# Plain fp32 operands in place of rounded halves and remainders in a kernel's first attention stage

## What was changed

All products of phase_a take fp32 operands as they are: the two operands of product2 are the 128 and the 64 rows. The fp32r halves and the remainders of the weights, of the convolution's output, of the pooled activations, of the DFT's first result and of three packed transposes are gone, and with them VectorE's subtractions; ScalarE still copies the packed transposes and the first DFT's result out of PSUM, while the convolution's output and the pooled activations are read where they are. The weights come with two DMAs into their tiles, behind the first two input tiles on the same queue, with no staging and no barrier. The first tap of the next tile now waits for the pointwise product, which reads the accumulator itself.

```diff
+def product2(nc, out, act, act_cols, w, w_cols, act_moves, start, stop):
+
+
+    last = None
+    for part, rows in enumerate((slice(0, P), slice(0, D2))):
+        x = act[rows, part, act_cols]
+        y = w[rows, part, w_cols]
+        lhs, rhs = (y, x) if act_moves else (x, y)
+        last = nc.tensor.matmul(out, lhs, rhs, start=start and part == 0, stop=stop and part == 1,
+                                skip_group_check=True)
+    return last
...
+def pack(nc, ps, b0, pk, sig):
+    nc.scalar.copy(pk[:, 0, :], ps[:, b0, :]).then_inc(sig.sem, 1)
+    nc.scalar.copy(pk[0:D2, 1, :], ps[0:D2, b0 + 1, :]).then_inc(sig.sem, 1)
...
-        W = sb("W", [P, 2, 2, A_TOT], F32R)
-        CS = sb("CS", [P, 2, 2, P], F32R)
+        W = sb("W", [P, 2, A_TOT])
+        CS = sb("CS", [P, 2, P])
-        split_weights(nc, stack, "aw", [
-            (io["a_w"].rearrange("p a n -> p (a n)"),
-             W[:, 0].rearrange("p a n -> p (a n)"), W[:, 1].rearrange("p a n -> p (a n)")),
-            (io["dft_t"], CS[:, 0].rearrange("p a n -> p (a n)"), CS[:, 1].rearrange("p a n -> p (a n)"))])
...
-        cv = two("cv", [P, 2 * (NB + NB // 2) * CONV_T], F32R)
-        pk = two("pk", [P, 3, N], F32R)
+        pk = two("pk", [P, 2, N])
+        pq = two("pq", [P, NG, 2 * KP])
...
+            for u in range(2):
+                sp.dma_start(xin[u][:, :, :], io["x"][u]).then_inc(loaded[u].sem, 16)
+            sp.dma_start(W[:, :, :], io["a_w"]).then_inc(weights, 16)
+            sp.dma_start(CS[:, :, :], io["dft_t"].rearrange("p (a n) -> p a n", a=2)).then_inc(weights, 16)
...
-            def conv_lows(it, u):
-                for c, (c0, c1) in enumerate(((0, NC), (NC, NC + NC // 2))):
-                    dve.wait_ge(conv_h.sem, conv_h.now(it, u, c + 1))
-                    nc.vector.tensor_tensor(cv[u][:, NC * 3 // 2 + c0:NC * 3 // 2 + c1], acc[u][:, c0:c1],
-                                            cv[u][:, c0:c1].bitcast(F32), ALU.subtract).then_inc(conv_l.sem, 1)
...
-                for u in range(2):
-                    dve.wait_ge(hp_h.sem, hp_h.now(it, u, 1))
-                    nc.vector.tensor_tensor(pk[u][:, 1, :], mx[u][:, 0].rearrange("p b s -> p (b s)"),
-                                            pk[u][:, 0, :].bitcast(F32), ALU.subtract).then_inc(hp_l.sem, 1)
-                    dve.wait_ge(hp_h.sem, hp_h.now(it, u, 2))
-                    nc.vector.tensor_tensor(pk[u][D2:P, 2, :], mx[u][0:D2, 1].rearrange("p b s -> p (b s)"),
-                                            pk[u][0:D2, 2, :].bitcast(F32), ALU.subtract).then_inc(hp_l.sem, 1)
                 fill(1)
-                for u in range(2):
-                    dve.wait_ge(pq_h.sem, pq_h.now(it, u))
-                    nc.vector.tensor_tensor(split4(pq[u][1]), dft_out(u, 0), split4(pq[u][0].bitcast(F32)),
-                                            ALU.subtract).then_inc(pq_l.sem, 1)
                 fill(1)
...
-                for u in range(2):
-                    dve.wait_ge(t1.sem, t1.now(it, u))
-                    pack_low(nc, dve, ps, 4 * u, pk[u], p1h, p1l, it, u)
...
-                    conv_lows(it + 1, u)
...
-            def conv_highs(it, u):
-                for c, (c0, c1) in enumerate(((0, NC), (NC, NC + NC // 2))):
-                    act.wait_ge(conv.sem, conv.now(it, u, 2 * (TAPS - 2) + c + 1))
-                    nc.scalar.copy(cv[u][:, c0:c1], acc[u][:, c0:c1]).then_inc(conv_h.sem, 1)
...
-                    act.wait_ge(conv_l.sem, conv_l.now(it, u))
+                for u in range(2):
+                    act.wait_ge(pw_done.sem, pw_done.now(it, u))
...
-                    pe.wait_ge(conv_h.sem, conv_h.now(it, u))
-                    pe.wait_ge(conv_l.sem, conv_l.now(it, u))
+                    pe.wait_ge(conv.sem, conv.now(it, u))
                     pe.wait_ge(router.biased.sem, router.biased.last(it, u))
-                    hi, lo, m = 0, NC * 3 // 2, NC // 2
+                    m = NC // 2
                     for c in range(2):
                         for h in range(2):
                             out = ps[:, 4 * u + 2 * c + h, 0:m]
                             w = w_at("pw", c * P, P)
-                            xh, xl = cv[u][:, hi + h * m:hi + (h + 1) * m], cv[u][:, lo + h * m:lo + (h + 1) * m]
-                            nc.tensor.matmul(out, W[:, 0, 0, w], xh, start=True, stop=False)
-                            nc.tensor.matmul(out, W[:, 1, 0, w], xh, start=False, stop=False)
-                            nc.tensor.matmul(out, W[:, 0, 0, w], xl, start=False, stop=False)
                             r = slice(64 * h, 64 * h + 64)
-                            xh, xl = cv[u][r, hi + NC:hi + NC + m], cv[u][r, lo + NC:lo + NC + m]
-                            nc.tensor.matmul(out, W[r, 0, 1, w], xh, start=False, stop=False)
-                            nc.tensor.matmul(out, W[r, 1, 1, w], xh, start=False, stop=False)
-                            last = nc.tensor.matmul(out, W[r, 0, 1, w], xl, start=False, stop=True)
+                            nc.tensor.matmul(out, W[:, 0, w], acc[u][:, h * m:(h + 1) * m], start=True, stop=False)
+                            last = nc.tensor.matmul(out, W[r, 1, w], acc[u][r, NC:NC + m], start=False, stop=True)
                     last.then_inc(pw_done.sem, 1)
 
                 for u in range(2):
-                    pe.wait_ge(hp_h.sem, hp_h.now(it, u))
-                    pe.wait_ge(hp_l.sem, hp_l.now(it, u))
+                    pe.wait_ge(act_r.sem, act_r.now(it, u))
                     for g in range(NG):
-                        last = product5(nc, ps[:, 4 * u + g // 2, (g % 2) * 256:(g % 2) * 256 + 2 * KP], pk[u],
+                        last = product2(nc, ps[:, 4 * u + g // 2, (g % 2) * 256:(g % 2) * 256 + 2 * KP],
+                                        mx[u][:, :, :, :].rearrange("p c b s -> p c (b s)"),
                                         slice(g * P, (g + 1) * P), W, w_at("fft"), False, True, True)
...
-                            nc.tensor.matmul(out, CS[:, 0, c, :], pq[u][0][:, g, cc], start=True, stop=False)
-                            nc.tensor.matmul(out, CS[:, 1, c, :], pq[u][0][:, g, cc], start=False, stop=False)
-                            last = nc.tensor.matmul(out, CS[:, 0, c, :], pq[u][1][:, g, cc], start=False, stop=True)
+                            last = nc.tensor.matmul(out, CS[:, c, :], pq[u][:, g, cc], start=True, stop=True)
...
-                    pe.wait_ge(p1h.sem, p1h.now(it, u))
-                    pe.wait_ge(p1l.sem, p1l.now(it, u))
+                    pe.wait_ge(p1.sem, p1.now(it, u))
                     for c in range(2):
-                        last = product5(nc, ps[:, 4 * u + 2 + c, :], pk[u], slice(0, N), W, w_at("q", c * P, P), True, True, True)
+                        last = product2(nc, ps[:, 4 * u + 2 + c, :], pk[u], slice(0, N), W, w_at("q", c * P, P), True, True, True)
...
```

More of the change, by code:

```diff
@@ L394, in phase_a @@
         loaded, consts = dma("loaded"), stack.new("a_consts")
-        setup = stack.new("a_setup")
+        setup, weights = stack.new("a_setup"), stack.new("a_weights")
         identity = stack.new("a_identity")
-        conv0, conv, conv_h, conv_l = sig("conv0", 2), sig("conv", 2 * (TAPS - 1)), sig("convh", 2), sig("convl", 2)
+        conv0, conv = sig("conv0", 2), sig("conv", 2 * (TAPS - 1))
         pw_done, pooled, act_r = sig("pwdone"), sig("pooled", 2), sig("relu", 2)
-        hp_h, hp_l = sig("hph", 2), sig("hpl", 2)
-        ftd, pq_h, pq_l = sig("ftd"), sig("pqh"), sig("pql")
+        ftd, pq_up = sig("ftd"), sig("pqup")
         fts, bs_up, y_ready = sig("fts"), sig("bsup"), sig("y", 2)
@@ L403, in phase_a @@
         s2, m2, v2, r2, n1 = sig("s2", 4), sig("m2", 4), sig("v2"), sig("r2"), sig("n1", 4)
-        t1, p1h, p1l = sig("t1"), sig("p1h", 2), sig("p1l", 2)
+        t1, p1 = sig("t1"), sig("p1", 2)
         q_ps, q_up, k_ps, v_ps, v_up = sig("qps"), sig("qup", 2), sig("kps"), sig("vps"), sig("vup")
@@ L408, in phase_a @@
         ptt, pta, ptv, pv, rd, at = sig4("ptt"), sig4("pta", 2), sig4("ptv"), sig4("pv"), sig4("rd"), sig4("at")
-        t2, p2h, p2l = sig("t2"), sig("p2h", 2), sig("p2l", 2)
+        t2, p2 = sig("t2"), sig("p2", 2)
         hbias, pr, h1 = sig("hbias"), sig("pr"), sig("h1")
         s3, m3, pl3, n2, base, tt = sig("s3", 4), sig("m3", 4), sig("pl3", 6), sig("n2", 4), sig("base"), sig("tt", 4)
-        t3, p3h, p3l = sig("t3"), sig("p3h", 2), sig("p3l", 2)
+        t3, p3 = sig("t3"), sig("p3", 2)
         gt, xh, xl = sig("gt"), sig("xh", 2), sig("xl", 2, credit=True)
@@ L423, in phase_a @@
             sb(f"sm{u}", [P, 2 * PAIRS * P]) for u in range(2)]]
-        pqn = NG * 2 * KP
-        pq = [[c[:, hl * pqn:(hl + 1) * pqn].rearrange("p (g n) -> p g n", g=NG) for hl in range(2)] for c in cv]
         def dft_out(u, b0):
@@ L441, in _ @@
             sp.dma_start(mask[:, :], io["a_mask"]).then_inc(consts, 16)
+            for u in range(2):
```

(61 more changed lines are left out.)

## The computation

```python
def _L0_tok_ref(x, w_dw, b_dw, w_pw, b_pw, gamma, beta):
    h = jnp.transpose(x, (0, 2, 1))
    h = jax.lax.conv_general_dilated(h, w_dw, window_strides=(1,), padding='SAME', dimension_numbers=('NCH', 'OIH', 'NCH'), feature_group_count=d) + b_dw[None, :, None]
    h = jnp.einsum('od,bds->bos', w_pw[:, :, 0], h) + b_pw[None, :, None]
    h = jax.nn.relu(h)
    h = jax.lax.reduce_window(h, -jnp.inf, jax.lax.max, (1, 1, 2), (1, 1, 2), 'VALID')
    h = jnp.transpose(h, (0, 2, 1))
    y = jnp.real(jnp.fft.fft2(h))
    ...
    return (y - mu) * jax.lax.rsqrt(var + EPS) * gamma + beta

h = _L0_tok_ref(...)
h = h + _L0_attn_ref(_layernorm(h, axis=-1), ...)    # 12 heads of 16, causal softmax
h = h + _L0_ffn_ref(_layernorm(h, axis=-1), ...)     # 16 experts, 4 chosen
h = h + _L1_attn_ref(_layernorm(h, axis=-1), ...)
h = h + _L1_ffn_ref(_layernorm(h, axis=-1), ...)
```

## Where the time went without the edit

| what | value |
|---|---|
| time, median of 3 runs | 4605.01 us |
| the profiled execution's span | 4610.8 us |
| mean granted TensorE clock | 0.729 of 2.4 GHz |
| VectorE busy over the span | 3033.7 us (66%) |
| TensorE matmuls busy over the span | 2836.8 us (62%) |
| start of the first pointwise matmul | 43.8 us |

### Its profile

How to read it: one execution, slowest core, us unless ns; L and a number is a source line. 1 busy time by engine, 2 the same in 40 slices (tenths; PEclk the granted TensorE clock), 3 DMA queues, 4 the chain that set the end, 5 groups by cost and what they waited for, 6 DMA issues and landing times. The chain is left out here.

```text
span 4610.8 us, 64268 instructions
## 1 busy us (share of the span) xinstructions
PE 2836.8 (62%) x17186; PEld 2300.1 (50%) x17187; DVE 3033.7 (66%) x6792; ACT 1194.8 (26%) x2560; POOL 1680.2 (36%) x1823
## 2 busy tenths in 40 slices
PE   4656666665639699999942535353343525256999
PEld 3545555554525477777731424243342415145888
DVE  5676676667679766666648685868677786755222
ACT  2222222222220244344421222222222122122333
POOL 1221232123250344444433434343443434344443
PEclk8676666667655799999975756676665656566999
DMA  1100000000030233333320202020101101042221
GB/s 47 37 0 36 36 25 11 36 36 7 29 111 6 58 95 97 96 95 97 93 87 3 56 0 55 0 55 9 46 19 36 34 21 48 7 61 73 67 67 46
DMA packets 137307, 211.54 MB, mean 46 GB/s; under 512 B 33655, under 2 KB 99465, under 8 KB 137192
## 3 DMA queue, kind: packets, MB, share of 16 engines
q0 software_dynamic: 39168, 101.51, 8.5%
q1 hardware_dynamic: 98024, 108.92, 7.7%
HBM read 143.43 MB, written 71.63 MB: 47 GB/s over the span
## 5 line engine op out<-in xcount | busy, mean ns | idle before, releaser
L1239 POOL DMA_INDIRECT b_sb_X<-rows_b,b_sb_own x264 | 329.9, 1250 | 237.8 <-POOL b_sb_own L1236 223.5
L2118 PE MATMUL c_ps<-c_sb_W,c_sb_yh 128*128 128x192 f32 (+1 forms) x256 | 82.6, 416 | 494.0 <-DVE c_sb_yl L1939 494.0
L1734 POOL DMA_INDIRECT c_sb_e<-slot_rows,c_sb_ownslots x288 | 329.7, 1145 | 101.0 <-issue 84.9
L229 PE MATMUL c_ps<-c_sb_ident,c_sb_nb 128*128 128x128 f32 x192 | 49.0, 405 | 459.1 <-DVE c_sb_nb L222 362.4
L1344 PE MATMUL b_ps<-b_sb_W,b_sb_xk 128*128 x1320 | 300.8, 358 | 36.5 <-DVE b_sb_pick L1317 35.6
L2118 PEld LDWEIGHTS c_ps<-c_sb_W,c_sb_yh 128*128 128x128 f32 (+1 forms) x256 | 55.1, 268 | 516.9 <-issue 512.8
L125 PE MATMUL c_ps<-c_sb_pk,c_sb_W 128*128 128x512 f32 x960 | 276.3, 440 | 14.0 <-DVE c_sb_pk L245 14.0
L229 PEld LDWEIGHTS c_ps<-c_sb_ident,c_sb_nb 128*128 128x128 f32 x192 | 33.2, 206 | 467.3 <-DVE c_sb_nb L222 368.8
L550 DVE SCALAR_TENSOR_TENSOR a_sb_acc<-a_sb_xin,a_sb_cols,a_sb_acc 128x992 f32<-128x992 f32 x216 | 244.9, 1179 | 12.4 <-ACT a_sb_acc L709 11.9
L1344 PEld LDWEIGHTS b_ps<-b_sb_W,b_sb_xk 128*128 128x128 f32 x1320 | 216.7, 189 | 65.6 <-issue 43.8
L1513 DVE TENSOR_TENSOR d_sb_hl<-d_ps,d_sb_hh 128x768 fp32r<-128x768 f32 x66 | 63.2, 957 | 271.8 <-ACT d_sb_hh L1496 271.8
(11 more groups left out here) (388 smaller groups left out, 8814.1 us busy)
## 6 DMA issues: line engine op xcount, KB each, us to landing
slot_rows<-b_sb_y SPq DMA_DIRECT2D x264, 96.0 KB, 1.6
a_sb_xin<-x SPq DMA_DIRECT2D x18, 780.0 KB, 6.2
rows_b<-a_sb_xs SPq DMA_DIRECT2D x16, 768.0 KB, 3.7
bw_stage<-b_w SPq DMA_DIRECT2D x36, 256.0 KB, 2.9
base<-a_sb_hb SPq DMA_DIRECT2D x16, 384.0 KB, 2.3
c_sb_hb<-base SPq DMA_DIRECT2D x16, 384.0 KB, 7.8
rows_d<-c_sb_hb SPq DMA_DIRECT2D x16, 384.0 KB, 2.8
rows_d<-c_sb_yh SPq DMA_DIRECT2D x16, 384.0 KB, 2.5
```

The lines of the kernel that those rows point to most:

```text
L229: nc.tensor.transpose(ps[:, b0, g * P:(g + 1) * P], src[:, g, 0:P], ident[:, :])
L1239: nc.gpsimd.indirect_dma_start(X[j][:, :, :].rearrange("p a n -> p (a n)").bitcast(F32), None, io["rows_b"], bass.IndirectOffsetOnAxis(own ...
L1734: nc.gpsimd.indirect_dma_start(ye[u][r], None, io["slot_rows"], bass.IndirectOffsetOnAxis(own_slots[u][:, r:r + 1], 0), bounds_check=P * B ...
L2118: last = nc.tensor.matmul(out, a, b, start=n == 0, stop=n == 5)
```

## On the chip

New time over old: 1.0335, so slower.

The changed kernel takes 4763.17 us (median of four runs, 4758.07 to 4764.73) against 4602.08 us for the kernel before in the same comparison: ratio 1.0335, 95% interval 1.0309 to 1.036. The prediction was 4570 us, with a range to 4725 us.

A forecast was written before the change was run, and what follows sets the result against it. TensorE was taken as the longest single piece of a chain alternating with VectorE, ScalarE and GpSimd. Products +2, +4, +1, waits -5, -4 an iteration: -15 over eight; once -20; giving 4570 us, range 4385 to 4725.

The forecast's parts named there:

- Two records a matmul, two cycles a column: Plain fp32 products of the first attention stage: each matmul becomes two records, two cycles a column taken as likelier than one.
- The favourable rival: Plain fp32 records take one cycle a column: pointwise product falls by 11 us, the sum by about 26 an iteration, 4375 us.
- The products' terms, +2, +4, +1 and 0 us an iteration: TensorE per iteration: pointwise +2, Q and K +4, V and projection +1 together, the two DFT products roughly unchanged.
- The DFT products "cancel roughly": The two DFT products, with 8 and 16 records fewer, come out about even per iteration.
- What comes back: Waits per iteration: remainders ahead of the router and the gate's operands -5, the DFT's wait for packed remainders -4.
- The prologue's -20 us: Once, at the start: no staged weights (10 us), and the pointwise product starts after the first tile's half of the taps.
- The way to slower: Plain fp32 lets the granted clock fall to 0.50 in Q, K, V and projection, doubling their 24 us an iteration: 4760 us.

## Looking back

### Why the prediction was wrong

The kernel got slower, from 4602 to 4763 us, where 4570 us was forecast. The main cause: the plain fp32 products take 226 us more on TensorE over the eight iterations of the stage (519 us before, 745 after: pointwise +53.0, DFT over the width +64.6, over the tokens +4.2, Q and K +49.5, V and projection +60.1, gate -5.2), and only 63 us of waits and 20 us of prologue come back. (A record is one TensorE matmul in the profile; each plain fp32 matmul written shows as two.) What makes them dear, beyond their columns, is a price that every plain fp32 record pays: 103 ns at 2.4 GHz and 153 ns at 1.2 GHz, measured by cutting Q and K, and in another run the pointwise product, into four times as many records with the same columns. The load of the record's 128 columns of weights is part of it: with Q and K in weight blocks of 64 columns a record took 24.5 ns less. What the rest of the price is stays open. Beside this, the DFT over the width ran at the lower clock to its end; of its 64.6 us that explains 54 at most (an estimate, worked out below).

- **Two records a matmul, two cycles a column.** This was the step read as likelier from the scores' records, and it holds: with the price of a record taken off, 512 columns are 423 ns at 2.4 GHz and 496 columns 824 ns at 1.2 GHz. The Trainium skill, page "FP8 and Floating Point Precision", section "TensorE Precision Notes", gives true fp32 four passes through the array; these runs agree, as two records of two cycles a column. The favourable rival, one cycle a column and 4375 us, is out.
- **The products' terms, +2, +4, +1 and 0 us an iteration.** This is the step that failed. They priced a record by its columns and left out what it costs beside them, the load of its weights among it. Measured an iteration: pointwise +6.6, Q and K +6.2, V and projection +7.5, the two DFT products +8.6, and the gate, which had no term, -0.7. Without the gate that is +29 where +7 was forecast, 175 of the 193 us between the forecast and the time; at 153 and 103 ns a record, the price beside the columns is about 23 us an iteration over 192 records (an estimate, at the clocks granted), enough for all of it. The Q and K stage of the kernel before could mislead: its 40 fp32r records of 512 columns in 9.42 us are 235 ns each, only 22 ns above one cycle a column. Its pointwise product gave the warning: 48 records of 496 columns in 24.66 us are 514 ns each, 101 ns above one cycle a column at 1.2 GHz, and the forecast set this measured time against bare columns. The narrow products suffered more than the wide ones, since for them the price is the larger share of a record: V's and the projection's 192 columns are 160 ns and the record is 262.
- **The DFT products "cancel roughly".** Their record count fell (40 and 48 to 32 and 32), but the first took 15.27 us in place of 6.4 to 7.9. It ran at 1.2 GHz to its end, where before the granted clock rose on the way (0.50, then 0.74). At the full clock, with records like V's (262 ns for 192 columns), it would take an estimated 8.5 us, so the clock is at most 6.8 us an iteration, 54 us in all, and less against the kernel before, whose DFT had the full clock in a part only. This term missed by the clock as well as by the price of a record. The pointwise product ahead of it is not what kept the clock down: with that product back in fp32r the plain fp32 DFT took 15.27 us again in every iteration, and with that product alone in plain fp32 the fp32r DFT took its 6.5 to 7.9 us. Whether it was the DFT's own plain fp32 records or the 3.79 us wait that no longer stood ahead of them was not tested.
- **What comes back.** About -9 us an iteration was forecast for the waits that VectorE's remainders caused; -7.9 was measured. The nearness is in part luck. The wait ahead of the DFT gave -3.9, for -4 forecast; the waits ahead of the gate and the pointwise product gave -1.9 for -5, as the 3.20 us that were read stood in four of seven iterations; and -2.1 came from the waits ahead of Q and the projection, which had no term. The prologue's -20 us was -19.8, but of other parts: the convolution's taps began 7.2 us earlier (20.10 to 12.94), where 10 were forecast, and the first pointwise product followed them 12.6 us sooner, where about 11 were. TensorE's long waits for VectorE did not shorten with VectorE's work: the one behind the second DFT, for the normalisation, is 128.6 us over the eight iterations both times.
- **The way to slower.** The rival that plain fp32 holds the clock down in Q, K, V and the projection named 4760 us, close to the 4763 measured, but by luck: in these stages the clock was granted in full (1.00) in every window read. The scores it leaned on, at 0.50, were an exception in the kernel before: the other fifteen of the sixteen stretches of scores took 2.2 to 2.4 us, at 1.00.
- **The convolution's overlap.** Its first tap now waits for the pointwise product. With the pointwise product alone in plain fp32, that wait included, the kernel took 4634.3 us, ratio 1.0067; with all the others and without that wait, 4716.19 us, ratio 1.0243. So the wait is not where the loss is.

The weight load as a cost of its own is in the Trainium skill, page "TensorE: Matmul & The Clock Gate", section "LDWEIGHTS (loading the stationary operand)": the time is the number of weight columns over 1.2 GHz. Halving Q's and K's weight blocks to 64 columns agrees that the time falls with the columns of weights, but saved 24.5 ns where an estimate by that rule makes it 53; the measurement decides, about 0.38 ns a column at the full clock, between 64 and 128 columns. The same page, section "Weight-path perf modes", keeps its fast load from fp32 input; whether that is why the fp32r records of Q and K in the kernel before show so little of their load, or whether it was hidden, no run here tells.

### What to carry to other kernels

Price a plain fp32 product by its records, not by its columns alone: two records for each matmul written, each two cycles a moving column plus a price of its own, here 103 ns at 2.4 GHz and 153 ns at 1.2 GHz with 128 weight columns. Compare like with like: a measured time of the old form holds such a price already, bare columns of the new form do not. Rounded halves and remainders in fp32r can be the cheaper form even with more records written and VectorE work to make them; set their waits (here 63 us) against what the plain products add on TensorE (here 226 us). Read the granted clock of each stage anew after the change, as the DFT over the width shows. When a forecast takes a rate from one row, take the intercept too, from rows of two widths at one clock.

### What the runs showed of the hardware that was not expected

TensorE worked without a break for 46 us (pointwise product and first DFT) at a granted clock of 0.50, and the clock rose only in the last us of the DFT over the tokens behind them (0.58 on the mean of its 6.4 us). It fell again in the wait of 16 us that follows, stood at 0.50 in the 3.4 us of transposes, and was 1.00 in Q, K and V. Cutting the pointwise product's records to a quarter of their columns changed nothing in this for the pointwise product and the first DFT. The fp32r pointwise product of the kernel before stood at 0.50 as well for its 24.7 us. What lets the clock rise stays open.

In the changed kernel the two weight loads of a matmul are recorded together, at its start, and the next pair only when its columns have passed, as in Q and K at 2.4 GHz (view of TensorE's weight loads):

```profile
638.09 0.29 PEld L138 LDWEIGHTS a_ps<-a_sb_pk,a_sb_W 64*128 64x128 f32 x2 [0.76 <-issue]
639.14 0.30 PEld L138 LDWEIGHTS a_ps<-a_sb_pk,a_sb_W 128*128 128x128 f32 x2 [0.76 <-issue]
```

A load every 1.05 us for a pair of records, and 0.76 us between them in which no load is recorded: the next matmul's weights are not seen to come ahead of time. The place of the records proves little by itself, though: the fp32r loads of Q and K before are recorded at their own matmuls' starts too, 18 of them in 3.97 us, and there a record costs only 22 ns beyond its columns. Since both loads of a matmul stand at its start, these runs do not tell whether each record pays its own load or the matmul pays both at once; the sum, 206 ns a matmul at 2.4 GHz and 306 at 1.2 GHz, is the same.
